# An expert stage that works on pairs of row tiles, with its operand rows for attention set in the first block

## The edit

The expert stage goes by pairs of tiles, in straight code where there were loops over four tiles. Each turn of TensorE is now: four transposes of pair n+1, two transposes of the gated pair n-1, four gate-up products of pair n, two down products of pair n-1. Each of the copies and the SiLU and the multiplication covers both tiles of a pair. The gathers and the stores stay one per tile, with four buffers each. The constant rows of the keys are written as float32 words that hold two bfloat16 ones, on VectorE in the first block, after the row numbers for the gathers are ready; the expert stage's buffers moved within `shared` so that they leave those rows alone.

```diff
-            for r in range(RING):
-                dve.wait_ge(ffn[0]["ye_stored"][r], 16 * NK)
-            dve.wait_ge(at["wqk_ready"], 2 * HC)
-            for i in range(BUFS):
-                last = nc.vector.memset(kT[i][ROWS // 32 * 32:P, :, :], 1.0)
-            last.then_inc(at["ones_set"], 1)
...
+            if f == 0:
+                dve.wait_ge(s["source_ready"], 1)
+                for i in range(BUFS):
+                    nc.vector.memset(kT_words[i], TWO_ONES).then_inc(at["ones_set"], 1)
...
+            def transpose_in(n):
+                for i, j in enumerate(pair(n)):
+                    pe.wait_ge(s["xe_loaded"][j % RING], 16 * (j // RING + 1))
+                    for c in range(HC):
+                        last = nc.tensor.transpose(bank[n % 2][:, i * H + c * P:i * H + (c + 1) * P],
+                                                   xe[:, j % RING, c * P:(c + 1) * P], ident[:, :])
+                    last.then_inc(s["xe_transposed"], 1)
...
+            def gate_up(n):
+                pe.wait_ge(s["xeT_ready"], n + 1)
+                for i in range(2):
+                    e = expert_of(n, i)
+                    for c in range(HC):
+                        last = nc.tensor.matmul(bank[2 + n % 2][:, i * 2 * I:(i + 1) * 2 * I], xeT[:, n % 2, i, c, :],
+                                                wgu_sb[:, e, c, :], start=(c == 0), stop=(c == HC - 1))
                 last.then_inc(s["gu_done"], 1)
...
+            transpose_in(0)
+            read_experts(0)
+            for n in range(PAIRS):
+                if n + 1 < PAIRS:
+                    transpose_in(n + 1)
+                if n > 0:
+                    transpose_hid(n - 1)
+                gate_up(n)
+                if n > 0:
+                    down_mm(n - 1)
+                if n + 1 < PAIRS:
+                    read_experts(n + 1)
+            transpose_hid(PAIRS - 1)
+            down_mm(PAIRS - 1)
...
+            def evac_in(n):
+                act.wait_ge(s["xe_transposed"], 2 * n + 2)
+                nc.scalar.copy(xeT[:, n % 2, :, :, :].rearrange("p i c n -> p (i c n)"), bank[n % 2][:, :]).then_inc(s["xeT_ready"], 1)
...
+            def evac_out(n):
+                dve.wait_ge(s["down_done"], n + 1)
+                for j in pair(n):
+                    if j >= RING:
+                        dve.wait_ge(s["ye_stored"][j % RING], 16 * (j // RING))
+                r = 2 * n % RING
+                nc.vector.tensor_copy(ye[:, r:r + 2, :].rearrange("p r h -> p (r h)"), bank[6 + n % 2][:, :])\
+                    .then_inc(s["ye_ready"], 1)
+
+            for n in range(PAIRS):
+                gated(n)
+                if n > 0:
+                    evac_out(n - 1)
+                evac_hid(n)
+            evac_out(PAIRS - 1)
```

More of the change, by code:

```diff
@@ L25, in macaron_block @@
     NE_T = B * S * TOPK // P + E
+    PAIRS = NE_T // 2
     RING = 4
-    NK = NE_T // RING
     LOADS = 4
@@ L150, in macaron_block @@
                    .bitcast(BF16).rearrange("p (h n) -> p h n", h=HEADS) for i in range(BUFS)] for a in range(2))
+        TWO_ONES = 1.0 + 127.0 / 2 ** 16
+        kT_words = [(shared[:, (2 + i) * half:(3 + i) * half] if i < 2 else spare[:, half:2 * half])[ROWS // 32 * 32:P, :]
+                    for i in range(BUFS)]
         wqk_in = spare[:, 0:HC * 2 * H].rearrange("p (c f) -> p c f", c=HC)
@@ L165, in macaron_block @@
         got = [[gathered_rows[:, r, k, :] for k in range(TOPK)] for r in range(RING)]
[L166 to L171, removed]
-        ye = shared[:, 0:RING * H].rearrange("p (r h) -> p r h", r=RING)
+        xe = shared[:, RING * H:2 * RING * H].rearrange("p (r h) -> p r h", r=RING)
+        att = sb("att", [P, 2, H])
+        ye = shared[:, 0:RING * H].rearrange("p (r h) -> p r h", r=RING)
+        free = 2 * RING * H
+        xeT = shared[:, free:free + 4 * H].rearrange("p (u i c n) -> p u i c n", u=2, i=2, c=HC)
+        silu = shared[:, free + 4 * H:free + 4 * H + 4 * I].rearrange("p (u i f) -> p u i f", u=2, i=2)
+        hid = shared[:, free + 4 * H + 4 * I:free + 4 * H + 8 * I].rearrange("p (u i f) -> p u i f", u=2, i=2)
+        hidT = sb("hidT", [P, 2, 2, P])
         mix = sb("mix", [P, 2, H])
@@ L227, in later, with pair @@
             eng.wait_ge(s, b * per + n)
-        def exists(j):
-            return not isinstance(j, int) or 0 <= j < NE_T
+        def pair(n):
+            return (2 * n, 2 * n + 1)
         block = ctx.enter_context(nc.Block())
@@ L322, in part @@
                     if b < BUFS:
-                        after(sp, at["ones_set"], 1)
+                        after(sp, at["ones_set"], BUFS)
                     for slot_no in SLOT_OF[kind]:
@@ L572, in store_normed, with store @@
                              rows[:, i, :, :]).then_inc(s["xn_stored"][i], 16)
-            def store(r, k):
-                sp.wait_ge(s["ye_ready"], k * RING + r + 1)
-                sp.dma_start(grouped_out[bass.ds((k * RING + r) * P, P), :], ye[:, r, :]).then_inc(s["ye_stored"][r], 16)
+            def store(j):
+                sp.wait_ge(s["ye_ready"], j // 2 + 1)
+                sp.dma_start(grouped_out[j * P:(j + 1) * P, :], ye[:, j % RING, :]).then_inc(s["ye_stored"][j % RING], 16)
             with sp.Fori(0, NT // RING // 2) as k:
@@ L591, in ffn_sync @@
                     sp.dma_start(wd_sb[:, g:g + 4, :], down[g:g + 4].rearrange("e i h -> i e h")).then_inc(wd_loaded, 16)
-            with sp.Fori(0, NK) as k:
-                for r in range(RING):
-                    store(r, k)
+            for j in range(NE_T):
+                store(j)
         @block.sync
@@ L641, in ffn_pool @@
             for r in range(RING):
-                pool.wait_ge(s["ye_stored"][r], 16 * NK)
+                pool.wait_ge(s["ye_stored"][r], 16 * (NE_T // RING))
             if f < NF - 1:
@@ L760, in ffn_tensor @@
                 place_tokens(turns - 1, r, False, r == PLACES - 1)
[L762 to L775, removed]
-                last.then_inc(s["gu_done"], 1)
@@ L778, in transpose_hid @@
[L778 to L785, removed]
+            expert = [[pe.alloc_register(f"expert{u}_{i}_f{f}") for i in range(2)] for u in range(2)]
@@ new lines, in transpose_in, with read_experts @@
+            def transpose_in(n):
[5 more added lines that the diff above has]
+                    last.then_inc(s["xe_transposed"], 1)
+            def read_experts(n):
+                for i, j in enumerate(pair(n)):
+                    pe.reg_load(expert[n % 2][i], eid[0:1, j:j + 1])
@@ new lines, in expert_of @@
+            def expert_of(n, i):
+                return pe.snap(expert[n % 2][i], min_val=0, max_val=E - 1)
+            def gate_up(n):
[5 more added lines that the diff above has]
+                                                wgu_sb[:, e, c, :], start=(c == 0), stop=(c == HC - 1))
+                last.then_inc(s["gu_done"], 1)
@@ new lines, in transpose_hid, with down_mm @@
+            def transpose_hid(n):
+                pe.wait_ge(s["hid_ready"], n + 1)
+                for i in range(2):
+                    last = nc.tensor.transpose(bank[4 + n % 2][:, i * P:(i + 1) * P], hid[:, n % 2, i, :], ident[:, :])
+                last.then_inc(s["hid_transposed"], 1)
+            def down_mm(n):
+                pe.wait_ge(s["hidT_ready"], n + 1)
+                if n > 1:
+                    pe.wait_ge(s["ye_ready"], n - 1)
+                for i in range(2):
+                    last = nc.tensor.matmul(bank[6 + n % 2][:, i * H:(i + 1) * H], hidT[:, n % 2, i, :],
+                                            wd_sb[:, expert_of(n, i), :], start=True, stop=True)
+                last.then_inc(s["down_done"], 1)
@@ L864, in ffn_scalar, with gate_silu @@
             last.then_inc(s["prob_ready"], 1)
[L866 to L872, removed]
+            def evac_in(n):
+                act.wait_ge(s["xe_transposed"], 2 * n + 2)
+                nc.scalar.copy(xeT[:, n % 2, :, :, :].rearrange("p i c n -> p (i c n)"), bank[n % 2][:, :]).then_inc(s["xeT_ready"], 1)
+            def gate_silu(n):
+                act.wait_ge(s["gu_done"], n + 1)
+                gate = bank[2 + n % 2][:, :].rearrange("p (i f) -> p i f", i=2)[:, :, 0:I]
+                nc.scalar.activation(silu[:, n % 2, :, :], gate, ACT.Silu).then_inc(s["silu_ready"], 1)
             def second_parts(k):
@@ L893, in ffn_scalar @@
             nc.scalar.preload_act_table(ACT.Silu)
[L894 to L902, removed]
+            evac_in(0)
+            for n in range(PAIRS):
+                if n + 1 < PAIRS:
+                    evac_in(n + 1)
+                gate_silu(n)
         @block.scalar
@@ L1044, in ffn_vector @@
                 .then_inc(s["source_ready"], 1)
[L1047 to L1073, removed]
@@ L1074, in ffn_vector, with gated @@
-            expert_round(NK - 1, range(RING + 2))
+            if f == 0:
+                dve.wait_ge(s["source_ready"], 1)
+                for i in range(BUFS):
```

(11 more changed lines are left out.)

## The program it belongs to

```python
x = x + 0.5 * ffn(layernorm(x))      # x: (16, 256, 256) float32, so 4096 rows
x = x + attn(layernorm(x))           # 16 heads of 16, causal, softmax
x = x + 0.5 * ffn(layernorm(x))      # the same weights as the first ffn

def ffn(x):                          # 16 experts, each row goes to 2
    p = sigmoid(x @ gate_w.T); p = p / p.sum(-1)
    w, idx = top_k(p, 2); w = w / w.sum(-1)
    gate, up = split(einsum('th,ehf->etf', x, gate_up_proj), 2)   # 256 -> 2 * 128
    y = einsum('eti,eih->eth', silu(gate) * up, down_proj)        # 128 -> 256
    return sum of w[k] * y[idx[k]] over the two choices
```

## Baseline

| | |
|---|---|
| median of 3 runs | 897.78 us (895.65 to 899.18) |
| profiled execution, its own time | 896.97 us |
| span of the profile | 895.2 us |
| busy: TensorE, VectorE, ScalarE, GpSimd | 74%, 64%, 41%, 44% |
| copy of 128x256 float32 (L1058) | 425 ns, 160 times |
| copy of 128x128 float32 (L1053) | 292 ns, 160 times |
| SiLU of 128x128 (L872) | 278 ns, 160 times |
| transposes of the gathered rows (L767) | first at 88.2 us, last at 793.0 us |

### Profiler output for the unedited kernel

The page is one execution under the profiler, slowest core; times in us unless marked ns, Lnnn a source line. Parts: engine busy times, 40 slices in busy tenths (PEclk is TensorE's granted clock), DMA queues, the critical chain, the costliest instruction groups (busy, mean ns, idle before and its releaser), DMA issues.

```text
span 895.2 us, 17838 instructions
## 1 busy us (share of the span) xinstructions
PE 661.6 (74%) x4998; PEld 506.3 (57%) x5017; DVE 574.1 (64%) x1599; ACT 366.2 (41%) x941; POOL 396.8 (44%) x467
## 2 busy tenths in 40 slices
PE   2614999999179999999999999863369999960000
PEld 2402888887056777777777776552148888840000
DVE  6596455555758888888888867466945555533332
ACT  2427343434025555566655555542553343410000
POOL 4101655552544544455555222330045555527773
PEclk9955999999579999999999999987569999985555
DMA  7670455557264443443444333022015555655443
GB/s 235 225 245 13 145 160 163 160 158 131 67 171 131 132 120 108 127 119 108 122 130 132 96 87 83 2 98 91 0 55 162 163 155 161 148 113 148 146 134 117
DMA packets 94135, 113.36 MB, mean 127 GB/s; under 512 B 11632, under 2 KB 84608, under 8 KB 94080
## 3 DMA queue, kind: packets, MB, share of 16 engines
q1 hardware_dynamic: 80224, 74.87, 27.1%
q0 software_dynamic: 13824, 37.77, 17.4%
q10 hardware_dynamic: 32, 0.02, 0.0%
HBM read 49.30 MB, written 33.55 MB: 93 GB/s over the span
## 4 chain that ended last, share of the span: by engine, by line
PE 62%; DVE 11%; POOL 7%; DMA 7%; issue 6%; ACT 4%; SPq 1%; DVEq 0%; ACTq 0%; POOLq 0%
PE bank L774 15%; PE bank L785 7%; POOL shared L649 6%; PE bank L352 5%; PE bank L411 5%; PE bank L397 5%; PE bank L372 5%; PE bank L767 4%; PE bank L359 3%; PE bank L431 3%; PE bank L375 3%; DMA shared<-normed,source 2%; PE bank L780 2%; DMA normed<-shared 2%; ACT shared L885 1%
## 5 line engine op out<-in xcount | busy, mean ns | idle before, releaser
L632 POOL DMA_INDIRECT shared<-normed,source x160 | 152.7, 955 | 214.8 <-DVE source L1043 111.3
L774 PE MATMUL bank<-wgu_sb,xeT 128*128 x640 | 167.9, 386 | 0.0
L306 POOL TENSOR_SCALAR_AFFINE_SELECT pr<-pr 128x512 f32<-128x512 f32 x128 | 81.2, 657 | 154.5 <-ACT pr L476 153.9
L534 DVE TENSOR_REDUCE mx<-bank 128x2 f32<-128x512 f32 (+1 forms) x192 | 127.0, 686 | 23.5 <-PE bank L375 15.9
L1053 DVE COPY hidT<-bank 128x128 f32<-128x128 f32 x160 | 46.7, 292 | 116.5 <-PE bank L780 101.5
L774 PEld LDWEIGHTS bank<-wgu_sb,xeT 128*128 128x128 f32 x640 | 111.3, 194 | 8.9
L476 ACT ACTIVATE pr<-bank 128x512 f32<-128x512 f32 x192 | 102.8, 608 | 30.6 <-PE bank L397 18.2
L868 ACT COPY xeT<-bank 128x256 f32<-128x256 f32 x160 | 59.6, 372 | 91.4 <-PE bank L767 85.2
L785 PE MATMUL bank<-wd_sb,hidT 128*128 x320 | 96.0, 383 | 0.0
L294 POOL DMA_INDIRECT gathered_rows<-grouped_out,slot x64 | 69.3, 1083 | 27.8 <-DMA grouped_out<-shared 13.5
L872 ACT ACTIVATE silu<-bank 128x128 f32<-128x128 f32 x160 | 44.5, 278 | 79.6 <-PE bank L774 73.2
(11 more groups left out here) (147 smaller groups left out, 1115.5 us busy)
## 6 DMA issues: line engine op xcount, KB each, us to landing
grouped_out<-shared SPq DMA_DIRECT2D x160, 128.0 KB
shared<-parts SPq DMA_DIRECT2D x154, 128.0 KB
spare<-parts SPq DMA_DIRECT2D x70, 128.0 KB
normed<-shared SPq DMA_DIRECT2D x16, 512.0 KB, 3.2
x_sb<-in_L_attn_x_dram SPq DMA_DIRECT2D x4, 1024.0 KB, 9.4
wgu_sb<-_L_ffn_gate_up_proj_dram SPq DMA_DIRECT2D x8, 512.0 KB, 8.9
out_dram<-x_sb SPq DMA_DIRECT2D x16, 256.0 KB
shared<-normed,source POOLq DMA_INDIRECT x160
```

The lines of the kernel that those rows point to most:

```text
L306: nc.gpsimd.affine_select(out=m, in_=m, compare_op=ALU.is_ge, fill=0.0, base=0, pattern=[[0, 4], [1, P]], channel_multiplier=-1).then_inc( ...
L534: nc.vector.tensor_reduce(mx[:, u, h0:h0 + nh], bank[3 + n % 2][:, :].rearrange("p (h k) -> p h k", h=nh), AX.X, ALU.max).then_inc(at["max ...
L632: nc.gpsimd.indirect_dma_start(xe[:, r, :], None, normed, bass.IndirectOffsetOnAxis(source[:, j:j + 1], 0)).then_inc(s["xe_loaded"][r], 16)
L774: last = nc.tensor.matmul(bank[2 + u][:, 0:2 * I], xeT[:, u, c, :], wgu_sb[:, e, c, :], start=(c == 0), stop=(c == HC - 1))
```

## Expected

The prediction took TensorE to bound the expert stages. Memsets off the path save 6 to 6.5 us and the stage ends add 5.4, a sum of -1 us; late gathers add 4, giving 901 us, range 890 to 925.

## Measured

The edit hardly moved the run time (+0.42%).

| | before | changed |
|---|---|---|
| median of 33 runs | 895.88 us | 900.17 us |
| ratio to before | | 1.0042, 95% interval 1.0033 to 1.0051 |
| span of the profile | 895.2 us | 897.3 us |
| busy: TensorE, VectorE, ScalarE, GpSimd | 74%, 64%, 41%, 44% | 74%, 61%, 38%, 44% |

A forecast was written before the change was run, and what follows sets the result against it.

The forecast's parts named there:

- TensorE bounds the stages, and larger copies on VectorE and ScalarE save nothing there: Expert stages: TensorE is busy 25.00 of 25 us, so larger copies on VectorE and ScalarE save nothing.
- The memsets of the keys' constant rows leave the path: Behind the first stage: without the three memsets of 3.47 us each, about 6 to 6.5 us are saved.
- Both ends of a stage cost 2.7 us together: Each stage's start (2.2 us later, less 0.4) and end (about 0.9 us) add twice 2.7 us, 5.4 us.
- Gathers that take over 4.8 us to land make TensorE wait: Expert stages' four gather buffers: TensorE waits perhaps 0.6 us a pair, over some eight pairs adding 4 us.
- The forecast's own rival: Gathers rarely over 4.8 us, start hidden, only memsets count: 891 us; faster by over 0.5% was given 0.25.

## Review

### Why the prediction was right

The time was forecast at 901 us in a range of 890 to 925; 900.17 us was measured, and the movement (up by 3.2 us forecast from 897.78, up by 3.8 us measured by the ratio of 1.0042) agrees. Of its three classes the forecast gave slower by over 0.5% the highest chance (0.45); the measured 0.42% lies in the class within 0.5%, which had 0.30. The main cause of the outcome is that two parts of opposite sign nearly cancel. The pairs alone made the kernel 8.1 us slower (ratio 1.009, 1.006 to 1.012); the keys' constant rows moved alone made it 5.1 us faster (0.9939, 0.9917 to 0.996). Three of the steps were mis-sized, and the errors cancel.

- **TensorE bounds the stages, and larger copies on VectorE and ScalarE save nothing there.** Right, and it is why 26 us less work on each of VectorE and ScalarE is worth nothing. The changed kernel fits 140 matmuls into the 25 us of the steady part, as many as before. Sixty tiles take 97.9 us by pairs and 97.8 us by single tiles, 1.63 us a tile. The Trainium skill ("TensorE: Matmul & The Clock Gate", section "Step-by-step: what each phase is for") says that the draining of one matmul overlaps the filling of the next, so that back to back their gap is shorter than the time of one alone. The trace agrees: a gate-up matmul is recorded with 386 ns, and eight of them start within 1.73 us, 216 ns each.
- **The memsets of the keys' constant rows leave the path, worth 6 to 6.5 us.** Right in kind, a little too large: 5.3 us in the trace, 5.1 us timed. The forecast ended at the mix, VectorE's first work on the gathered rows, and left out GpSimd's order. It issues eight gathers at 1.25 us, those of the second batch too, before it takes the reciprocal root of the first. The time from the last landed store to that root fell from 16.0 to 10.7 us and no further.
- **Both ends of a stage cost 2.7 us together.** This was the term of the sum that was mis-sized most: 3.7 us a stage by the traces of ten stages, four by pairs and six by single tiles. Counted from the moment when the row numbers for the gathers are written, the gate-up of tile 8 starts 3.0 us later by pairs, of which 0.4 us is transposes done early, so 2.6 us where 1.8 was forecast; the end costs the remaining 0.7 us and gives those 0.4 us back, so 1.1 us where 0.9 was forecast. At the start the forecast counted the two more gathers in front of the first gate-up, and that delay is there: 2.5 us. It had no term for TensorE's clock, whose granted level goes from half to full 11.4 to 13.3 us after that moment by pairs and 8.2 to 9.5 us by single tiles, nor for the new order of the turns. Taking single causes away does not help. With the first gate-up moved 1.5 us ahead, tile 8 came no earlier and the time was the same (1.0046 against 1.0042). With four single tiles first, the first gate-up stood where it was in the kernel before and the full clock came at 9.7 us, and tile 8 was still at 22.8 us, where single tiles throughout have 19.9 and pairs 22.9. How the 3.0 us divide between the gathers, the doubled steps at the half clock and the order of turns was not separated.
- **Gathers that take over 4.8 us to land make TensorE wait, worth 4 us.** Right in kind and, by the traces, nearly in size. Late in the first stage a gather again took 6.56 us to land, and TensorE waited for it. With eight gather buffers in place of four, which takes these waits away, the time from tile 68 to the landing of the last store was 24.1 us against 25.8 by pairs with four: 1.7 us a stage. Single tiles lose 0.4 us to the same cause (23.8 against 23.4 us in the stages without such a wait), so that 1.3 us a stage is the pairs' own. In the 60 tiles before, which took 97.4 us with eight buffers and 97.9 us on average with four, it is about 0.3 us a stage. Together that is about 3 us for both stages where 4 was forecast. The eight buffers themselves made the kernel slower (906.45 us), because they cost more at the start of the stages.
- **Rivals.** The forecast's own rival was that gathers are rarely late and the start is hidden, so that only the memsets count, at 891 us. That is the time of the kernel with the rows moved alone (891.05 us), but the start is not hidden and the gathers are late. That straight code costs the time was tried and is out: the kernel before with its four loops written out took 894.78 us against 894.73.

The terms by the traces are 2 x 5.2 us for the pairs less 5.3 us for the keys' constant rows, where the forecast had 9.4 less 6.2. That gives 5 us, over the 3.8 us that were timed; the two profiled executions alone differ by 2.1 us, and a stage by single tiles took 140.3 to 143.3 us in the six that were seen, in part by its waits for gathers. The forecast was met in part by luck: timed alone, the pairs cost 8.1 us and the rows gave 5.1 us, both a little over 1 us less than forecast, and the two errors cancel.

### What to carry to other kernels

Where one engine streams without a gap, fewer and larger instructions on the others save nothing. They double the grain of the pipeline, and that is paid whenever it fills and empties: here 3.7 us of 5.2 a stage, twice in the kernel. Nearly all of the rest is waits for gathers, because four buffers that come free in twos leave a late gather less time. To fill and empty with small pieces was tried and gave back less than 1 us of 3.8, in an order of turns that was made for pairs; an order that fits small pieces was not tried. When the stages of two kernels are compared by marks, a mark must mean the same in both. The last tile's gate-up starts 0.9 us behind its neighbour's by pairs and 1.6 us by single tiles, so the time behind it (7.2 against 5.6 us) makes the end look dearer and the late gathers look cheaper than they are. Two changes bundled into one should be timed apart: here the good one (0.6% faster) was hidden under the other (0.9% slower).

### What the runs showed of the hardware

Releases came late in two kernels while GpSimd issued gathers without a pause; that the gathers cause it is not shown. With eight gather buffers it issued fourteen in a row, at 0.95 + 0.30 us. ScalarE's SiLU then started at 102.94 though the matmuls that it waited for had been followed by others at 98.04; VectorE, ScalarE and GpSimd all went on between 104.4 and 104.7, and the gate-ups of the second and the third pair lay 8.0 us apart instead of 3.25. With four buffers and the first gate-up early the SiLU came 2.2 us behind the matmul that it otherwise follows by 0.2 us. The ends of matmuls are modelled in the record, so it is open whether TensorE itself was held up or its signals were; the mechanism wasn't found.

TensorE's granted clock was 0.50 at the start of every stage and went to 1.00 only 8.2 to 13.3 us after the row numbers for the gathers were written. It could fall again within a stage: with eight buffers TensorE stood still for 4.3 us, from 99.5 to 103.8, and the clock was at half from 101.6 to 108.5; after 3.1 us of standing in the second stage it stayed at full.

A gather's record on GpSimd is 0.95 us long whatever it takes to land: 2.7 us from its issue on quiet queues, and late in the first stage 6.3 us in the kernel before and 6.6 us in the changed one. The DMA engines were busy there for 0.77 and 0.84 of the time (205 to 222 us) against 0.58 and 0.60 in the steady part. The Trainium skill ("Perfetto Trace Analysis", section "DMA Instruction — SWDGE (GPSIMD)") says that the profile's end of such an instruction is when its descriptors have been made, not when the data has moved, and the traces agree.
